# Both edges of a middle stage: stores left under way across a barrier, a bias addition made a stage earlier, and a first tile projected ahead of the turned weights

**Trace summary.** One profiled execution on the slowest core, in us unless ns is written; L12 is line 12 of the kernel. 1 busy time (PEld: TensorE's weight loads), 2 busy tenths in 40 slices (PEclk: granted clock), 3 DMA queues, 4 the chain that ended last, 5 costly groups with the idle time before them and its releaser, 6 DMA issues. The chain is left out here.

```text
span 1692.0 us, 34760 instructions
## 1 busy us (share of the span) xinstructions
PE 1584.6 (94%) x13494; PEld 1412.5 (83%) x13494; DVE 1262.3 (75%) x2816; ACT 957.7 (57%) x1788; POOL 699.4 (41%) x963
## 2 busy tenths in 40 slices
PE   6999999999997899699999999999999999999865
PEld 4777777777776888589999999999999999999853
DVE  7677777776674688478877788777887877777587
ACT  3566666666653335366656566565665666666442
POOL 3232232322301454165646655574656564661110
PEclk9999999999998999899999999999999999999975
DMA  6543563535420012310000000010000000100000
GB/s 164 127 108 98 124 162 89 128 99 116 101 60 23 1 51 95 108 33 14 33 21 33 15 32 33 21 33 14 33 20 33 14 33 20 34 1 1 1 3 10
DMA packets 32548, 90.40 MB, mean 53 GB/s; under 512 B 8537, under 2 KB 17409, under 8 KB 32385
## 3 DMA queue, kind: packets, MB, share of 16 engines
q1 hardware_dynamic: 32384, 88.18, 19.6%
HBM read 39.90 MB, written 8.91 MB: 29 GB/s over the span
## 5 line engine op out<-in xcount | busy, mean ns | idle before, releaser
L384 DVE TENSOR_TENSOR c_p_lo<-c_turn_ps,c_p_hi 128x512 fp32r<-128x512 f32 x384 | 264.2, 688 | 143.9 <-ACT c_p_hi L335 136.4
L335 ACT ACTIVATE c_p_hi<-c_turn_ps 128x512 fp32r<-128x512 f32 x384 | 228.1, 594 | 242.3 <-PE c_turn_ps L245 240.6
L1049 DVE TENSOR_REDUCE a_chunk_max<-a_side_ps 128x1 f32<-128x512 f32 (+1 forms) x416 | 260.5, 664 | 90.5 <-PE a_side_ps L793 89.6
L353 ACT ACTIVATE c_prob<-c_score_ps,c_neg_max 128x836 f32<-128x836 f32 (+1 forms) x256 | 245.0, 957 | 35.0 <-DVE c_neg_max L422 32.0
L375 DVE TENSOR_REDUCE c_chunk_max<-c_score_ps 128x1 f32<-128x836 f32 (+2 forms) x384 | 257.2, 722 | 5.0 <-PE c_score_ps L275 5.0
L245 PE MATMUL c_turn_ps<-consts,c_prob 128*128 128x128 f32 (+1 forms) x1792 | 243.9, 274 | 6.5 <-DVE c_p_lo L384 6.4
L960 ACT ACTIVATE a_prob<-a_st_ps 128x1024 f32<-128x1024 f32 (+1 forms) x224 | 214.1, 959 | 59.2 <-PE a_st_ps L777 59.0
L245 PEld LDWEIGHTS c_turn_ps<-consts,c_prob 128*128 128x128 f32 (+1 forms) x1792 | 207.2, 140 | 24.5 <-DVE c_p_lo L384 12.5
L793 PE MATMUL a_side_ps<-a_stack,a_q_bd 96*128 96x512 f32 (+1 forms) x512 | 160.1, 389 | 12.6 <-DVE a_q_bd L1059 3.1
L777 PE MATMUL a_st_ps<-a_q_bd,a_stack 100*128 100x256 f32 (+1 forms) x832 | 151.6, 302 | 1.3 <-DVE a_q_bd L1059 1.2
L2520 POOL CAST c_rden_hi<-c_rden 128x4 fp32r<-128x4 f32 x32 | 6.0, 186 | 354.7 <-DVE c_rden L398 354.7
(11 more groups left out here) (391 smaller groups left out, 3793.6 us busy)
## 6 DMA issues: line engine op xcount, KB each, us to landing
a_stack<-a_k_hi SPq DMA_DIRECT2D x128, 200.1 KB, 4.2
a_stack<-a_k_lo SPq DMA_DIRECT2D x64, 200.1 KB, 4.2
a_ctx<-in_ctx_dram SPq DMA_DIRECT2D x16, 768.0 KB
ctx_rows<-in_ctx_dram SPq DMA_DIRECT2D x16, 768.0 KB
absorbed_queries<-b_q_out SPq DMA_DIRECT2D x16, 512.0 KB, 3.1
c_q_raw<-absorbed_queries SPq DMA_DIRECT2D x15, 512.0 KB, 3.2
w<-in_L_ffn_w_dram SPq DMA_DIRECT2D x2, 512.0 KB
fold_raw<-in_L_xattn_Wkv_dram SPq DMA_DIRECT2D x2, 512.0 KB
```

The costliest lines, as they stand in the source:

```text
L335: last = nc.scalar.activation(p_hi[u][:, 4 * c:4 * c + 4, P * j:P * j + P], turn_ps[c % 2][:].rearrange("p (t q) -> p t q", t=4), ACT.Copy)
L353: nc.scalar.activation(prob[s % 2][:, probs_of[c]], score_ps[:, cols], ACT.Exp, bias=neg_max[:, s % 2:s % 2 + 1], accum_out=sums[:, (s // ...
L384: last = nc.vector.tensor_tensor(p_lo[u][part], turn_ps[c % 2][:].rearrange("p (t q) -> p t q", t=4), p_hi[u][part].bitcast(F32), ALU.subt ...
L1049: nc.vector.reduce_max(out, rows, AX_X).then_inc(side_taken, 1)
```

**Timings so far.**

| what | value |
|---|---|
| time, median of 3 runs | 1686.81 us (1685.55 to 1694.83) |
| the profiled execution: its own time | 1694.02 us |
| the profiled execution: its span | 1692.0 us |
| granted TensorE clock over the span | 0.968 of full |
| PE busy | 1584.6 us (94%) |
| DVE busy | 1262.3 us (75%) |
| ACT busy | 957.7 us (57%) |
| POOL busy | 699.4 us (41%) |
| store of absorbed queries, issue to landing | 3.1 us median of 16 |

**Reference program.**

```python
# layer 0
x = x + (heads(xn, ctx) @ wo + bo)        # cross attention, 16 heads of 8; xn: normalised x
x = x + causal_attention(norm(x), W_KQV, W_O)   # rotary, 16 heads of 8
x = x + experts(norm(x), router_w, w1, w2)      # 8 experts, top 2
# layer 1: cross attention, 16 heads of 64, 1601 context rows and 64 latents as keys
latn = layernorm(x) * ln2_w + ln2_b
q = latn @ Wq                             # kernel: queries taken through Wq and Wk at once
scores = q k / 8; softmax; @ v; @ Wo
# then the mixing and the feed-forward of layer 1
```

**Patch.** Three things. The stores of the last tile count on a semaphore of their own, number 128, which the barrier at the end of the rest of layer 0 no longer waits for or clears; the second query buffer now lives on into the attention, which uses it for u_t, and so VectorE waits for that semaphore before its first write there, and the sync engine after its first loads; the clearing at the attention's end includes it. The waits for the pads in the attention's TensorE program move from its start to where the padding is first used. The bias is added by GpSimd in one piece near the end of the cross attention of layer 0. In the rest of layer 0, the projection of tile 0 goes ahead of the transposes, and on VectorE the sum and statistics of tile 0 go ahead of the copies to w_swap.

```diff
--- before.py
+++ after.py
-def semaphores_of_part(nc, ctx, tag):
+def semaphores_of_part(nc, ctx, tag, cleared_from=FIRST_SEMAPHORE):
...
-        nc.all_engine_barrier(sems_to_clear=range(FIRST_SEMAPHORE, FIRST_SEMAPHORE + len(made)))
+        nc.all_engine_barrier(sems_to_clear=range(cleared_from, FIRST_SEMAPHORE + len(made)))
...
 # attend
-    sem = semaphores_of_part(nc, ctx, tag)
+    sem = semaphores_of_part(nc, ctx, tag, KEPT_SEMAPHORE)
...
             first = kind == "first" and s == 1
+            if first and c == 0:
+                pe.wait_ge(prob_padded, 2)
...
-        lay.pe_start(pe)
-        pe.wait_ge(prob_padded, 2)
         body(0, "first")
...
 # cross_attention_0, GpSimd
                 heads_out(n)
+                if n == OCTETS - 3:
+                    pool.wait_ge(xn_done, TOK_TILES)
+                    pool.wait_ge(wo_masked, 3)
+                    nc.gpsimd.tensor_tensor(g.x_tok[:], g.x_tok[:], g.rest_0[4][:].unsqueeze(1).broadcast_to([P, TOK_TILES, D]),
+                                            ALU.add).then_inc(biased, 1)
...
 # rest_of_layer_0
-        q_out = two("q_out", [P, 2, HEADS, SEQ])
+        q_out = [sb("q_out0", [P, 2, HEADS, SEQ]), g.first.q_out]
...
-                                 q_out[e % 2][:, b].rearrange("p h q -> p (h q)")).then_inc(stored[e % 2], 16)
+                                 q_out[e % 2][:, b].rearrange("p h q -> p (h q)")).then_inc(
+                                     stored[e % 2] if e < TOK_TILES - 1 else g.last_stored, 16)
             sp.wait_ge(c_next, 32)
-            for j in range(2):
-                sp.wait_ge(stored[j], 32 * TOK_TILES // 2)
+            sp.wait_ge(stored[0], 32 * TOK_TILES // 2)
+            sp.wait_ge(stored[1], 32 * (TOK_TILES // 2 - 1))
...
-            nc.gpsimd.tensor_tensor(g.x_tok[:, 0, :], g.x_tok[:, 0, :], bo[:], ALU.add).then_inc(biased, 1)
...
-            nc.gpsimd.tensor_tensor(g.x_tok[:, 1:TOK_TILES, :], g.x_tok[:, 1:TOK_TILES, :],
-                                    bo[:].unsqueeze(1).broadcast_to([P, TOK_TILES - 1, D]), ALU.add).then_inc(biased, 1)
...
-            for i in range(3):
-                turn(qk_ps[:, P * i:P * i + P], raw[:, i, :])
...
+            def turn_projections():
+                for i in range(3):
+                    turn(qk_ps[:, P * i:P * i + P], raw[:, i, :])
+                turn_router_and_output()
...
             project(0)
+            turn_projections()
             turn_weights(0)
...
-            dve.wait_ge(w_copied, 3)
-            for odd in range(2):
-
-                nc.vector.tensor_copy(w_swap[:].rearrange("p m (r o) -> p m r o", o=2)[:, :, :, odd],
-                                      w_t[:, 0:2].rearrange("p m (r o) -> p m r o", o=2)[:, :, :, 1 - odd]).then_inc(w_swapped, 1)
             def add_input(a):
                 dve.wait_ge(projected, a + 1)
-                dve.wait_ge(biased, min(a + 1, 2))
...
             add_input(0)
             input_statistics(0)
+            dve.wait_ge(w_copied, 3)
+            for odd in range(2):
+
+                nc.vector.tensor_copy(w_swap[:].rearrange("p m (r o) -> p m r o", o=2)[:, :, :, odd],
+                                      w_t[:, 0:2].rearrange("p m (r o) -> p m r o", o=2)[:, :, :, 1 - odd]).then_inc(w_swapped, 1)
             take_turned(1)
...
 # cross_attention_1
-            t.u_t = sb("u_t", [P, HEADS, 2, SEQ])
+            t.u_t = f.q_out[:].rearrange("p b h q -> p (b h q)").rearrange("p (h b q) -> p h b q", h=HEADS, b=2)
...
             load_q(sp, 1)
             load_rest_1(sp, g, dram, t.weights_loaded)
+            sp.wait_ge(g.last_stored, 32)
...
-        def pe_start(pe):
-            pe.wait_ge(t.pads_set, 4)
...
             if u == 0 and not (kind == "first" and m == 0):
+                if kind == "first":
+                    pe.wait_ge(t.pads_set, 4)
...
-            if i == 0 and not (isinstance(k, int) and k == 0):
+            if i == 0 and isinstance(k, int) and k == 0:
+                dve.wait_ge(g.last_stored, 32)
+            elif i == 0:
...
 # build
+        g.last_stored = nc.alloc_semaphore("last_queries_stored", num=KEPT_SEMAPHORE)
```

More of the change, by code:

```diff
@@ L43 @@
 LN_EPS = 1e-5
-FIRST_SEMAPHORE = 128
+KEPT_SEMAPHORE = 128
+FIRST_SEMAPHORE = KEPT_SEMAPHORE + 1
 E0 = 8
@@ L578, in cross_attention_0 @@
         xn_turned, xn_t_done, q_proj, q_done, q_high, q_split = (sem(n) for n in ("xn_turned", "xn_t_done", "q_proj", "q_done", "q_high", "q_split"))
-        bqs_done, bias_made, bias_wide, wo_masked = (sem(n) for n in ("bqs_done", "bias_made", "bias_wide", "wo_masked"))
+        bqs_done, bias_made, bias_wide, wo_masked, biased = (sem(n) for n in ("bqs_done", "bias_made", "bias_wide", "wo_masked", "biased"))
         q_bd_done, k_high, scored, exp_done, pv_done = (sem(n) for n in ("q_bd_done", "k_high", "scored", "exp_done", "pv_done"))
@@ L1201, in first_batch_buffers @@
     f.q_hi, f.q_lo = (sb(n, [P, HEADS * SEQ], F32R) for n in ("first_q_hi", "first_q_lo"))
+    f.q_out = sb("last_queries", [P, 2, HEADS, SEQ])
     return f
@@ L1319, in rest_of_layer_0 @@
         w_turned, w_copied, w_swapped = (sem(n) for n in ("w_turned", "w_copied", "w_swapped"))
-        half_set, scale_set, rounded, biased, ones_set = (sem(n) for n in ("half_set", "scale_set", "rounded", "biased", "ones_set"))
+        half_set, scale_set, rounded, ones_set = (sem(n) for n in ("half_set", "scale_set", "rounded", "ones_set"))
         projected, x1_done, xa_done, xa_turned, xa_copied = (sem(n) for n in ("projected", "x1_done", "xa_done", "xa_turned", "xa_copied"))
@@ L1499, in queries, with turn_router_and_output @@
                 mm.then_inc(q_made, 1)
-            for i in range(3):
-                turn(qk_ps[:, P * i:P * i + P], raw[:, i, :])
[L1503 to L1507, removed]
+            def turn_projections():
+                for i in range(3):
+                    turn(qk_ps[:, P * i:P * i + P], raw[:, i, :])
+                turn_router_and_output()
+            def turn_router_and_output():
+                nc.tensor.transpose(qk_ps[:, 3 * P:3 * P + EXPERTS], router[:], g.consts[0:EXPERTS, C_IDENT:C_IDENT + EXPERTS])
+                for i in range(4):
+                    at, r = 32 * (i // 2), P * (i % 2)
+                    last = nc.tensor.matmul(turn_ps[at:at + 32, r:r + P], raw[:, 3, 32 * i:32 * i + 32], ident, start=True, stop=True)
+                last.then_inc(w_turned, 1)
             def project(a):
@@ L2513, in pe_values @@
             return last
-        lay.pe_start, lay.pe_job = pe_start, pe_job
+        lay.pe_job = pe_job
         def split_diag(pool, q, rden, ident, diag_done):
```

**Predicted.** The prediction took gains at the two edges of the rest of layer 0, where TensorE stands still, to be handed on whole: 1686.8 - 4.1 (far) - 1.0 (near) = 1681.7 us, range 1677 to 1687 us.

**Outcome.** About level: a run takes 0.38% less time than it did.

| | before | after |
|---|---|---|
| time, median of 20 runs | 1691.87 us (1685.55 to 1694.83) | 1684.99 us (1680.58 to 1687.84) |
| ratio | | 0.9962, 95% interval 0.9954 to 0.9970 |
| the profiled execution: own time, span | 1694.02, 1692.0 us | 1684.89, 1683.0 us |
| granted TensorE clock over the span | 0.968 | 0.975 |

The ratio is 6.4 us of 1691.87 us, with an interval of 5.1 to 7.8 us. The two profiled executions are 9.0 us apart, because the one of the kernel before was among the slowest of its twenty runs; their difference is not the gain.

What follows compares the result with a forecast made beforehand.

Steps and rivals of the forecast that it cites:

- Far edge: End of the rest of layer 0: without waiting for stores to land or pads, first score near 706.8 us, gain about 4.1 us.
- Near edge: Start of the rest of layer 0: projection ahead of transposes and normalisation no longer held up, less added copies, gain 1.0 us.
- the 1.17 us of transposes: Near the start of the rest of layer 0: weight transposes ahead of the projection took 1.17 us; projection now goes first.
- up to 1.4 us for the normalisation: First tile's normalisation, read as held up by GpSimd's bulk bias addition: 1.69 us, should need about 0.3 us.
- The moved addition: Bias addition, about 2.1 us of GpSimd, moved into layer 0's cross attention, where GpSimd is mostly idle; counted as nothing.
- The other side: Stores delay the next queries' load, far edge gains nothing, moved addition holds VectorE up 2.1 us: about 1689 us.

Runs made afterwards that it cites:

- far edge alone: The kernel before with only the last two stores left under way and the pads waited for later; ratio 0.9978 (0.9961 to 0.9996) to before.
- near edge alone: The changed kernel with the last stores waited for ahead of the barrier and the pads at the attention's start again; ratio 0.9979 (0.9962 to 0.9995) to before.
- late bias: The changed kernel with GpSimd's two bias additions and VectorE's waits for them back in the rest of layer 0; ratio 0.9965 (0.9948 to 0.9982) to before.
- 6 and 11 unused matmuls: The changed kernel with 6 extra matmuls behind TensorE's last queries and 11 behind the first pair's scores; ratio 0.9963 (0.9952 to 0.9974) to before.

**Why the prediction of 5 us was right, and which of its terms were not.**

The change made the kernel 0.38% faster (ratio 0.9962, 0.9954 to 0.9970; 6.4 us). I had forecast 5.1 us, within 0.5%. That the time itself, 1684.99 us, came within 3.3 us of the forecast 1681.7 us is in part luck: the base of three runs was 5 us too low, and the gain came out larger than forecast. The main cause is the wait for the last two stores, which stood between the two parts for every engine: with that wait alone put back the way from the first store's issue to the next part's first load is 5.37 us instead of 2.24 us, and the kernel is back at a ratio of 0.9988 (0.9973 to 1.0002). The second cause is a collision of GpSimd and VectorE at the start of the part, and a longer stretch of the lower TensorE clock that goes with it.

**Far edge, forecast 4.1 us: right mechanism, measured 3.7 us.** Landing 3.1 us, pads 0.6 us, by putting either wait back. The term was 0.4 us too large because I priced the barrier by the other edge, at 1.05 us from the end of GpSimd's last product to TensorE's start; from the end of the issues (704.05 us) to the next part's first load it is 1.45 us. With the far edge alone the kernel took 0.9978 (0.9961 to 0.9996) of before.

**Near edge, forecast 1.0 us: a wrong sum, and 1.5 to 2.3 us in the traces.** With the near edge alone the kernel took 0.9979 (0.9962 to 0.9995) of before. I counted the 1.17 us of transposes that no longer stand ahead of the projection, and up to 1.4 us for the normalisation that was held up. The first is worth nothing: with the transposes put back ahead of the projection, the first rotary product starts 9.02 us after the part's first load, as in the changed kernel, though the projection starts 2.0 us later. The normalisation stands in VectorE's order behind the copy of a block of turned weights, and TensorE's work up to that block is the same in both orders. With the normalisation moved ahead of that copy, the rotary product came 0.8 us earlier. The second is the whole gain in the traces: taking the bias away while the old order stays moves the first rotary product from 10.53 us (11.31 us in a second kernel with the late bias and the old order) to 9.02 us. VectorE's 0.34 us normalisation took 1.69 us before and 2.08 us in that second kernel; in all four kernels with the late bias and the old order it took 1.61 to 2.08 us and ended 0.08 us after GpSimd's long addition.

But the hold-up itself is the smaller part. The normalisation ended 7.22 us after the part's first load before (532.00 us) and 6.83 us after it in the changed kernel (530.94 us), 0.39 us apart. The other 1.12 us lie behind it, in TensorE's matmuls; the kernel before, then the changed kernel:

```profile
532.06 0.33 PE L1494 MATMUL b_in_ps<-consts,b_xa 128*128 128x128 f32 x1 [2.40 <-DVE b_xa L1803]
...
533.36 1.06 PE L1594 MATMUL b_qk_ps<-b_xa_t,b_w_t 128*128 128x128 f32 x4
```

```profile
530.99 0.33 PE L1499 MATMUL b_in_ps<-consts,b_xa 128*128 128x128 f32 x1 [1.04 <-DVE b_xa L1813]
...
532.03 0.61 PE L1604 MATMUL b_qk_ps<-b_xa_t,b_w_t 128*128 128x128 f32 x4
```

TensorE had stood still for 2.40 us instead of 1.04 us, and from 532 to 536 us its granted clock was 0.60 instead of 1.00. The four kernels with the hold-up all show this (2.31 to 2.97 us still, then 1.06 us for the four matmuls); of the ten without it, none does (0.61 us). No run varied the pause alone, so that the pause lowered the clock is argued, not shown. My sum had no term for it.

Taking the bias away is one cure, and letting other VectorE work meet the addition is another: with the late bias put back but the new order, the addition fell on two copies (1.46 us instead of 0.36 us), the rotary product started about 0.4 us later than in traces of equal clock with the early bias (8.29 against 7.86 and 7.93 us), and the ratio stayed 0.9965. Both cures together are what the change does, and within the 3 us that these runs resolve one would have done.

The Trainium skill has this rule in "SBUF — State Buffer", "Who interferes with whom": a copy or tensor_scalar of VectorE in its two-port mode and a GpSimd instruction exclude each other for a whole instruction. The traces agree for the normalisation, which ended 0.08 us after the addition four times. The same section says that a VectorE instruction with at most one SBUF input, outside those modes, does not contend; the traces agree for the copy of the weights out of PSUM, which took 0.69 us beside the addition of before and 0.69 us without it.

**The moved addition, forecast nothing: right.** 2.38 us of GpSimd at 508.5 us, with nobody waiting for it.

**The other side did not come.** I had named two ways to a slower kernel. One was that the stores still under way hold up the load of the next queries behind them, so that GpSimd starts on it no earlier. In the changed kernel GpSimd starts on it 3.96 us after the load's issue (709.46 against 705.50 us), before the change 3.44 us (713.72 against 710.28 us). So it is 0.5 us slower behind the stores in this trace, and 0.4 to 1.5 us slower over the eight traces in which a load followed the stores by 2.2 to 2.3 us (3.83 to 4.91 us against 3.30 to 3.49 us), of the 3.1 us that I feared. The other was that the moved addition holds VectorE up; VectorE's one operation beside it (509.60 us) took 0.68 us, as before the change.

**What the sum left out.** The two edges in the traces give 3.7 and 1.5 to 2.3 us (10.53 or 11.31 less 9.02), 5.2 to 6.0 us together. That lies within the measured 5.1 to 7.8 us, so nothing more need be there. Whether TensorE's clock adds to it is not settled. It moves between its two levels, 1.2 and 2.4 GHz, in the stretches with pauses, and not at the same places in each run. Over the 20 runs of the changed kernel the time falls by 0.9 us for each 0.001 of mean granted clock. Its mean clock was 0.9764, and 0.9736 in 35 runs of the kernel before. Straight lines through the runs, read at a clock of 0.975, give 1685.7 us for the changed kernel and 1689.0, 1689.7 and 1689.4 us for three sets of runs of the kernel before, 3.3 to 4.0 us apart; the remaining 2 to 3 us come together with the higher clock. In the one set that ran both kernels again, the lines are 4.4 us apart (1685.0 and 1689.4 us) of 5.4 us in all, so only 1 us is left for the clock. That is a correlation, and a part of it is arithmetic, since a slow idle stretch cut out raises the mean. The attempt to show it as a cause failed: 20 unused matmuls in the gap of the kernel before raised the clock from 705 to 715 us from 0.59 to 0.95 and left the time as it was (1.0007, 0.9995 to 1.0020).

The same moves of the clock eat gains inside one trace. The changed kernel was 1.5 us ahead at the first rotary product, and at the start of the second tile's attention its score matmuls ran at the lower level:

```profile
558.28 1.91 PE L1653 MATMUL b_s_ps<-b_k_bd,b_q_bd 128*128 128x256 f32 x4
```

The same four took 1.02 us in the trace of before. At its last normalisation of xa (654.6 against 654.8 us) nothing of the near edge's gain was left in that execution; at the last tile's stores it was 1.0 us ahead again (179.15 us after the part's first load, before 180.15 us). In the profiled executions of the kernels with one cure put back, one (late bias) had these matmuls fast and kept the gain and the other did not, with the same total over 12 runs. A single trace of this part cannot price a microsecond; twenty runs of each kernel price the whole change to about 1.4 us.

No version was shown to beat the changed kernel: the one with 6 and 11 unused matmuls had 0.9963, the one with the normalisation first 0.9975, beside 0.9968 for the changed kernel itself in the same set of runs.

**What to carry to other kernels.**

At the end of a stage, ask for each transfer who needs it landed, and move the wait to the first that does; here 3.1 us of landing left the path for the price of a buffer that lives on and one semaphore that the barrier leaves alone. When one small VectorE operation takes five times its usual time and ends with a GpSimd operation, moving either in time is enough; doing both brought nothing measurable here. Before counting the time of work put later in one engine's order, look at what the next engine does ahead of the awaited operation: an operation in its queue may wait for the sum of both pieces in either order.

**What the runs showed of the hardware that was not expected.**

- A barrier of all engines at the end of a part took 1.44 to 1.46 us from the end of the sync engine's last DMA issue to its next issue, in eight traces of kernels that did not wait for the stores. In the ninth, where 14 unused matmuls kept TensorE busy until 1.7 us after that issue, it took 2.85 us.
- A float32 128x128 matmul with float32 operands is recorded as two and took 0.226 us a pair at the higher clock (48 of them in 10.88 us at a granted clock of 1.00).
- Filling TensorE's 5 us pause kept its clock up only until the scores behind it: in the kernel before with 20 unused matmuls the clock fell in the midst of the first scores, after a pause of 2.2 us, and at 715 to 725 us the granted clock was 0.71, as without them (0.72).
- Over 20 runs of one program the mean granted clock went from 0.973 to 0.981 and the time from 1687.84 to 1680.58 us. That spread is as large as the effect of the whole change. The Trainium skill says in "TensorE: Matmul & The Clock Gate", "What's actually happening", of the slow matmuls at a kernel's start alone that their number is "run-variable"; no run here shows that the spread lies there.
